# One extra wait of TensorE on its own signal in the expert loops of a macaron block

## Chip, cores and metric

The kernel runs on one core of a Trainium2 chip. The metric is the device time of one execution in microseconds (us), the median of several runs. The profile shows one further execution of the same program.

## What is computed

The block is a macaron layer: half a mixture-of-experts feed-forward, an attention layer, and the same feed-forward again with the same weights, on 8 sequences of 256 rows of 128 values (2048 rows).

```python
x = x + 0.5 * ffn(layernorm(x))
x = x + attn(layernorm(x))
x = x + 0.5 * ffn(layernorm(x))
```

The feed-forward, cut to what matters here (8 experts, 2 chosen for each row, D = 128, F = 512):

```python
h = einsum('td,edf->etf', xt, W1) + b1[:, None, :]
h = _layernorm(relu(h), g1, be1)
y = einsum('etf,efd->etd', h, W2) + b2[:, None, :]
y = _layernorm(relu(y), g2, be2)
out = einsum('te,etd->td', gate, y)
```

## The kernel before

Five engines run their own instruction streams and meet only in semaphores. The program has three stages: the first feed-forward (f1), attention (at), the second feed-forward (f2). In each feed-forward the kernel first finds each row's two experts and sorts the 4096 (row, expert) choices by expert into at most 39 tiles of 128 slots; all slots of a tile have one expert. The tiles are then worked in 20 pairs, numbered n = 0 to 19 (the last one has a single tile). This is the expert loop, and each stage has one. Pairs 0 and 1 and pairs 16 to 19 are written out; pairs 2 to 15 are a loop on every compute engine, with two pairs to an iteration (`Fori(1, PAIRS // 2 - 2)`). GpSimd's part is written out in full.

On TensorE one pair n is a `body` (L580), and it does four things in this order:

- `turn_h` (L561): eight transposes of the pair's two rectified hidden tiles `hh` (128 x 512 each; shown as `wide`) into banks 5 and 6 of PSUM, L567. The last one raises the signal `hTp`.
- `turn_x` (L544): transposes of the two gathered input tiles of pair n + 2 into bank 0, L549; the last one raises `xTp`.
- `hidden` (L552): the first product of pair n + 1. For each of its two tiles a small product puts the bias b1 into a bank (3 x 128 times 3 x 512, L557) and the W1 product is added to it (L558; each shows as two matmuls). The last one raises `h`.
- `second` (L570): the second product of pair n itself, eight W2 products (L576; sixteen matmuls), from `hT`, the copy of the transposes. The last one raises `A`. Ahead of it TensorE waits for `hTc` and `ya`.

ScalarE's `body` (L435) waits for `hTp`, copies banks 5 and 6 to `hT` (L439, raises `hTc`), copies bank 0 to `xT` (L410, after `xTp`), takes square roots (L421, L425), rectifies pair n + 1 after `h` (L417), and scales the finished rows (L432, raises `yf`). VectorE takes the statistics of the rectified tiles (L757), and in `y_part` waits for `A` and brings `second`'s result from bank 7 into `yy` (L772, raises `ya`), then takes its statistics. GpSimd gathers the input rows of pair n + 4 by indirect DMA after `xTp` of pair n + 2 (L304) and scatters the finished rows of pair n - 1 after `yf` (L311).

So `hTp`, `xTp`, `h` and `A` are signals that TensorE raises as matmuls end, and three engines wait for them. Semaphores count up: `hTp` of pair n is there when the count is n + 1.

Of the kernel before, what the change touches and what calls it, by code (L numbers as in the profile page):

```python
# [44 lines left out]
def experts(eng, eid, n, count):  # L45

    v = eng.value_load(eid[0:1, bass.ds(n, 1)], min_val=0, max_val=NE ** PACK - 1)
    return [(v >> (3 * k)) & (NE - 1) for k in range(count)]
# [29 lines left out]
def build(nc, x, Wq, Wk, Wv, Wo, lq1, lk1, lq2, lk2, Wr, br, W1, b1, g1, be1, W2, b2, g2, be2, out, stages=("f1", "at", "f2")):  # L78
    with ExitStack() as ctx:
# [400 lines left out]
        def moe_tensor(pe, S, first):  # L480
# [63 lines left out]
            def turn_x(m, i, u, k=2):  # L544
                if not (isinstance(m, int) and m == 0):
                    pe.wait_ge(S["xTc"], m)
                for j in range(k):
                    pe.wait_ge(S[f"xg{2 * u + j}"], i * 16 + 16)
                    last = pe.transpose(bank[0][:, j * P:j * P + P], xg[:, 2 * u + j, :], ident[:])  # L549
                last.then_inc(S["xTp"], 1)  # L550

            def hidden(m, u, es):  # L552
                pe.wait_ge(S["xTc"], m + 1)
                if not (isinstance(m, int) and m < 2):
                    pe.wait_ge(S["relu"], m - 1)
                for j, e in enumerate(es):
                    pe.matmul(bank[1 + 2 * u + j][:], ones16[0:3, :], b1p[:, bass.ds(e * FF, FF)], start=True, stop=False)  # L557
                    last = pe.matmul(bank[1 + 2 * u + j][:], xT[:, u, j, :], w1s[:, bass.ds(e * FF, FF)], start=False, stop=True)  # L558
                last.then_inc(S["h"], 1)

            def turn_h(n, u, k=2):  # L561
                pe.wait_ge(S["relu"], n + 1)
                if not (isinstance(n, int) and n == 0):
                    pe.wait_ge(S["hTc"], n)
                for j in range(k):
                    for c in range(FC):
                        last = pe.transpose(bank[5 + j][:, c * P:c * P + P], hh[:, u, j, c * P:(c + 1) * P], ident[:])  # L567
                last.then_inc(S["hTp"], 1)

            def second(n, u, es):  # L570
                pe.wait_ge(S["hTc"], n + 1)
                if not (isinstance(n, int) and n < 1):
                    pe.wait_ge(S["ya"], n)
                for j, e in enumerate(es):
                    for c in range(FC):
                        last = pe.matmul(bank[7][:, j * DIM:(j + 1) * DIM], hT[:, u, j, c * P:(c + 1) * P],  # L576
                                         w2c[:, bass.ds(e * (FC * DIM) + c * DIM, DIM)], start=(c == 0), stop=(c == FC - 1))
                last.then_inc(S["A"], 1)

            def body(n, i, u, e, kx=2, kh=2, k=2):  # L580

                turn_h(n, u, k)
                if kx:
                    turn_x(n + 2, i + 1, u, kx)
                if kh:
                    hidden(n + 1, 1 - u, e[2:2 + kh])
                second(n, u, e[0:k])

            def shared_bias(q):
# [5 lines left out]
            else:  # L595
                for m in range(2):
                    if m:
                        pe.wait_ge(S["xTc"], 1)
                    for j in range(2):
# [4 lines left out]
                        if m + j < 2:  # L604
                            keep_warm(3, 6)
            e = experts(pe, eid, 0, 6)
            hidden(0, 0, e[0:2])
            pe.wait_ge(s_w2c, 2)
            pe.wait_ge(s_b2c, 2)
            pe.wait_ge(S["gTc"], 1)  # L610
            for n in range(2):
                body(n, 0, n, e[2 * n:])
            with pe.Fori(1, PAIRS // 2 - 2) as i:
                e = experts(pe, eid, i * 4, 6)
                for u in range(2):
                    body(i * 2 + u, i, u, e[2 * u:])
            left = [min(2, max(0, SLOT_TILES - 2 * p)) for p in range(PAIRS + 2)]
            e = experts(pe, eid, 2 * PAIRS - 8, 7)
            pe.wait_ge(s_be2x, 1)
            for n in range(PAIRS - 4, PAIRS):  # L620
                if n == PAIRS - 1:
                    shared_bias(0)
                body(n, n // 2, n % 2, e[2 * (n - PAIRS + 4):], kx=left[n + 2], kh=left[n + 1], k=left[n])
# [869 lines left out]
```

## Time and profile before

| | |
|---|---|
| median of 3 runs | 552.53 us (552.4 to 554.83) |
| the profiled execution's own time | 553.52 us |
| its span in the profile | 551.3 us |
| TensorE matmul busy | 450.2 us, 82% of the span |
| VectorE, ScalarE, GpSimd busy | 68%, 50%, 40% |
| expert loop of f1, first transposes of a pair to the last W2 product | 55 to 176 us |
| expert loop of f2, the same | 412 to 528 us |

How to read it: the timeline of one engine gives for each merged group of instructions its start, its length, and in brackets how long the engine stood idle ahead of it and what ended that. "remote" there, and "another core or an unknown queue" in the chain of waits, mean that a semaphore ended the wait but that no instruction of the profile ended at that moment which would explain it. "issue" means that nothing the profile shows was waited for. The ends of matmuls are modelled.

### The profile page before, as it was taken

Reading aid. Unit: us, or ns where it says so; the run is one execution under the profiler, and the core shown is the slowest. Engines: PE = TensorE matmul, PEld = TensorE weight load, DVE = VectorE, ACT = ScalarE, POOL = GpSimd, SP = SyncE. Lnnn points to the kernel's source line nnn. Section 1 sums busy time; section 2 is a strip of 40 time slices with the busy share of each in tenths; the row PEclk is TensorE's granted clock in tenths of the full one; section 3 lists DMA queues with packets and bytes.
Section 4 is the critical chain, followed back from the end, with each engine's and each line's share of the span. In section 5 each row is a group of like instructions: output and inputs, shape, how many; then the busy total and the mean of one; then the engine's idle time right before and its main releaser. Section 6 shows DMA issues by size and latency. Waiting matters only on the chain.

```text
span 551.3 us, 11831 instructions
## 1 busy us (share of the span) xinstructions
PE 450.2 (82%) x3682; PEld 288.8 (52%) x3683; DVE 372.5 (68%) x1279; ACT 276.7 (50%) x547; POOL 222.4 (40%) x273
## 2 busy tenths in 40 slices
PE   7997998889998265888888887777989999999940
PEld 7752665556665144455455455454636665566620
DVE  4876465666677467868888877757735666666756
ACT  2582544555564244566666677462016555555520
POOL 8705365666543222042242221030054666665430
PEclk9587899999999567899999999996889999999985
DMA  8901011111110400000000000002011111112017
GB/s 232 293 1 38 20 45 43 38 38 43 40 32 26 141 27 2 1 1 2 2 0 0 0 2 2 2 1 77 0 39 30 43 43 43 43 40 41 28 53 202
DMA packets 24020, 24.17 MB, mean 44 GB/s; under 512 B 3817, under 2 KB 18801, under 8 KB 23986
## 3 DMA queue, kind: packets, MB, share of 16 engines
q1 hardware_dynamic: 18690, 12.95, 8.0%
q0 software_dynamic: 5296, 10.78, 7.3%
q8 instruction: 20, 0.33, 0.2%
q14 instruction: 14, 0.11, 0.1%
HBM read 15.43 MB, written 8.26 MB: 43 GB/s over the span
## 4 chain that ended last, share of the span: by engine, by line
PE 39%; DVE 16%; issue 14%; ACT 11%; another core or an unknown queue 8%; POOL 6%; DMA 4%; DVEq 1%; SPq 1%; ACTq 0%; POOLq 0%
PE bank L558 8%; PE bank L576 6%; PE bank L567 4%; DVE mx L1214 4%; POOL orr L883 3%; ACT wide L417 3%; PE bank L557 2%; DMA yk<-y_scratch 2%; PE bank L483 2%; PE bank L526 2%; ACT early L910 2%; PE bank L1003 2%; ACT hT L439 2%; PE bank L477 1%
## 5 line engine op out<-in xcount | busy, mean ns | idle before, releaser
L304 POOL DMA_INDIRECT xg<-xn_scratch,slot_u x78 | 75.8, 972 | 97.8 <-DVE slot_u L721 47.3
L311 POOL DMA_INDIRECT y_scratch<-yo,dest_u x78 | 77.5, 993 | 68.1 <-ACT yo L432 52.3
L576 PEld LDWEIGHTS bank<-w2c,hT 128*128 128x128 f32 x624 | 74.6, 192 | 37.6 <-issue 37.5
L576 PE MATMUL bank<-w2c,hT 128*128 x624 | 77.5, 277 | 14.4 <-ACT hT L439 13.9
L558 PE MATMUL bank<-w1s,xT 128*128 x156 | 89.1, 653 | 0.0
L439 ACT COPY hT<-bank 128x1024 f32<-128x1024 f32 (+1 forms) x40 | 39.6, 991 | 73.5 <-remote 45.4
L757 DVE BATCH_NORM_STATS2 st<-wide 128x6 f32<-128x512 f32 x78 | 50.3, 685 | 32.8 <-ACT wide L417 19.6
L1214 DVE TENSOR_REDUCE mx<-bank 128x4 f32<-128x1024 f32 (+1 forms) x48 | 58.6, 1223 | 16.8 <-PE bank L1034 16.2
L910 ACT ACTIVATE early<-bank 128x768 f32<-128x768 f32 x64 | 51.9, 814 | 31.1 <-PE bank L1054 30.3
L417 ACT ACTIVATE wide<-bank 128x1024 f32<-128x1024 f32 (+1 forms) x40 | 39.9, 997 | 11.7 <-issue 5.7
L567 PE MATMUL bank<-ident,wide 128*128 128x128 f32 x312 | 42.1, 278 | 3.4 <-issue 2.0
L772 DVE SCALAR_TENSOR_TENSOR yy<-bank,r,b2p 128x128 f32<-128x128 f32 x78 | 24.7, 351 | 25.5 <-remote 16.7
L877 POOL TENSOR_TENSOR ars<-ave,neg_half 128x2 f32<-128x2 f32 x8 | 5.6, 704 | 84.4 <-DVE ave L1176 84.4
L567 PEld LDWEIGHTS bank<-ident,wide 128*128 128x128 f32 x312 | 35.4, 143 | 7.9 <-issue 7.4
L902 ACT COPY wide<-bank 128x1024 bf16<-128x1024 bf16 x32 | 32.2, 1012 | 13.4 <-PE bank L1003 13.2
L883 POOL TENSOR_TENSOR orr<-oms,neg_half 128x16 f32<-128x16 f32 x7 | 20.4, 2907 | 40.5 <-DVE oms L1248 40.5
L558 PEld LDWEIGHTS bank<-w1s,xT 128*128 128x128 f32 x156 | 23.6, 191 | 17.9 <-issue 17.9
L557 PE MATMUL bank<-b1p,ones 3*128 x78 | 30.2, 387 | 1.4 <-ACT xT L410 1.4
L1025 PE MATMUL bank<-mrhs,mlhs 64*128 64x128 bf16 (+1 forms) x192 | 15.7, 242 | 18.0 <-DVE mx L1214 14.7
L432 ACT ACTIVATE yo<-yz,r 128x128 f32<-128x128 f32 x78 | 27.0, 393 | 3.8 <-DVE yz L795 3.2
L1046 PE MATMUL bank<-mxT,sel 64*128 64x384 bf16 x128 | 21.5, 333 | 7.4 <-ACT early L910 5.6
L425 ACT ACTIVATE sd<-mv,eps_c 128x2 f32<-128x2 f32 (+1 forms) x40 | 11.8, 296 | 31.1 <-issue 16.2
(273 smaller groups left out, 849.9 us busy)
## 6 DMA issues: line engine op xcount, KB each, us to landing
yk<-y_scratch SPq DMA_DIRECT2D x32, 128.0 KB, 2.3
w1s<-in_L_ffn_W_dram SPq DMA_DIRECT2D x1, 2048.0 KB, 15.7
xn_scratch<-xn SPq DMA_DIRECT2D x2, 1024.0 KB, 6.8
xg<-xn_scratch,slot_u POOLq DMA_INDIRECT x78
y_scratch<-yo,dest_u POOLq DMA_INDIRECT x78
out_dram<-xs SPq DMA_DIRECT2D x8, 128.0 KB, 2.0
g2b<-in_L_ffn_g_dram POOLq DMA_DIRECT2D x1, 512.0 KB, 5.6
early<-in_L_attn_Wq_dram SPq DMA_DIRECT2D x1, 64.0 KB, 8.7
```

Of the source, the lines that this page charges most:

```text
L304: pool.indirect_dma_start(out=xg[:, u, :], out_offset=None, in_=xn_dram, in_offset=bass.IndirectOffsetOnAxis(ap=slot_u[:, n:n + 1], axis=0 ...
L311: pool.indirect_dma_start(out=y_dram, out_offset=bass.IndirectOffsetOnAxis(ap=dest_u[:, 2 * p + j:2 * p + j + 1], axis=0), in_=yo[:, p % 2 ...
L417: act.activation(hh[:, u, 0:k, :], banks[:, 1 + 2 * u:1 + 2 * u + k, :], ACT.Relu).then_inc(S["relu"], 1)
L439: act.copy(hT[:, u, 0:k, :], banks[:, 5:5 + k, :]).then_inc(S["hTc"], 1)
L557: pe.matmul(bank[1 + 2 * u + j][:], ones16[0:3, :], b1p[:, bass.ds(e * FF, FF)], start=True, stop=False)
L558: last = pe.matmul(bank[1 + 2 * u + j][:], xT[:, u, j, :], w1s[:, bass.ds(e * FF, FF)], start=False, stop=True)
L567: last = pe.transpose(bank[5 + j][:, c * P:c * P + P], hh[:, u, j, c * P:(c + 1) * P], ident[:])
L576: last = pe.matmul(bank[7][:, j * DIM:(j + 1) * DIM], hT[:, u, j, c * P:(c + 1) * P], w2c[:, bass.ds(e * (FC * DIM) + c * DIM, DIM)], star ...
L757: last = dve.bn_stats(st1[:, u, j, :], hh[:, u, j, :])
L883: pool.tensor_tensor(orr[:], oms[:], neg_half[:, 0:2 * HEADS], ALU.pow).then_inc(A["rms"], 1)
L910: act.activation(prob[:, g], quad[:, low:low + 2, 0:3 * P], ACT.Exp).then_inc(A["prob"], 1)
L1214: dve.tensor_reduce(mx[:, c:c + 2 * per].rearrange("p (a q) -> p q a", q=2), quad[:, low:low + 2, :].rearrange("p q (a e) -> p q a e", a=p ...
```

## The change

`hidden` gets one more argument. In each of the 19 `body` calls of a stage that have a next pair, TensorE waits once for the count of `hTp` that its own transposes of this same `body` raise. The wait stands after the first bias product and ahead of the first W1 product. `hidden(0, 0, ...)`, ahead of the loop, is as before. No other line changes.

```diff
-            def hidden(m, u, es):
+            def hidden(m, u, es, turned=None):
                 pe.wait_ge(S["xTc"], m + 1)
                 if not (isinstance(m, int) and m < 2):
                     pe.wait_ge(S["relu"], m - 1)
                 for j, e in enumerate(es):
                     pe.matmul(bank[1 + 2 * u + j][:], ones16[0:3, :], b1p[:, bass.ds(e * FF, FF)], start=True, stop=False)
+                    if turned is not None and j == 0:
+                        pe.wait_ge(S["hTp"], turned)
                     last = pe.matmul(bank[1 + 2 * u + j][:], xT[:, u, j, :], w1s[:, bass.ds(e * FF, FF)], start=False, stop=True)
                 last.then_inc(S["h"], 1)
...
                 if kh:
-                    hidden(n + 1, 1 - u, e[2:2 + kh])
+                    hidden(n + 1, 1 - u, e[2:2 + kh], turned=n + 1)
                 second(n, u, e[0:k])
```

On TensorE, in the second pair of a loop iteration of f1, from the bias product of the first tile to the W1 product of the second. "ISA" is the instruction of TensorE's sequencer that works out the address of the expert's weights. Before:

```order
L557 MATMUL bank<-b1p,ones 128x512
L558 ISA
L558 MATMUL bank<-w1s,xT 128x512
L557 REGISTER_ALU x2
L557 ISA
L557 MATMUL bank<-b1p,ones 128x512
L558 ISA
L558 MATMUL bank<-w1s,xT 128x512
```

And with the change, the same place:

```order
L557 MATMUL bank<-b1p,ones 128x512
L560 ISA [waits f1_hTp]
L560 MATMUL bank<-w1s,xT 128x512
L557 REGISTER_ALU x2
L557 ISA
L557 MATMUL bank<-b1p,ones 128x512
L560 ISA
L560 MATMUL bank<-w1s,xT 128x512
```

Nothing has moved; the sequencer's address instruction of the first W1 product now carries the wait, so the sequencer hands out nothing behind it until `hTp` is there. Lines from L557 on stand two lower in the changed kernel (L558 is L560, L567 is L569, L576 is L578).

## Rows read from the trace of the kernel before

**Rows 1.** Page, busy shares; chain that ended last; one group of instructions.
```profile
PE 450.2 (82%) x3682; PEld 288.8 (52%) x3683; DVE 372.5 (68%) x1279; ACT 276.7 (50%) x547; POOL 222.4 (40%) x273
...
PE 39%; DVE 16%; issue 14%; ACT 11%; another core or an unknown queue 8%; POOL 6%; DMA 4%; DVEq 1%; SPq 1%; ACTq 0%; POOLq 0%
...
L439 ACT COPY hT<-bank 128x1024 f32<-128x1024 f32 (+1 forms) x40 | 39.6, 991 | 73.5 <-remote 45.4
```

**Rows 2.** Waits of ScalarE and TensorE: us in total, times, longest us.
```profile
ACT hT L439 <- remote: 45.4, 12, 4.1
...
ACT hT L439 <- PE bank L567: 23.9, 25, 2.3
...
PE bank L576 <- ACT hT L439: 13.9, 14, 1.4
```

**Rows 3.** TensorE's timeline, f1, pairs 8 and 9: start us, length us, what.
```profile
105.50 1.04 PE L567 MATMUL bank<-ident,wide 128*128 128x128 f32 x8
106.38 0.38 PE L549 MATMUL bank<-ident,xg 128*128 128x128 f32 x2
106.69 0.39 PE L557 MATMUL bank<-b1p,ones 3*128 x1
107.01 1.12 PE L558 MATMUL bank<-w1s,xT 128*128 x2
108.06 0.39 PE L557 MATMUL bank<-b1p,ones 3*128 x1
108.38 1.12 PE L558 MATMUL bank<-w1s,xT 128*128 x2
110.84 2.05 PE L576 MATMUL bank<-w2c,hT 128*128 x16 [1.33 <-ACT hT L439]
112.72 1.09 PE L567 MATMUL bank<-ident,wide 128*128 128x128 f32 x8
...
114.28 1.12 PE L558 MATMUL bank<-w1s,xT 128*128 x2
...
116.62 1.95 PE L576 MATMUL bank<-w2c,hT 128*128 x16
```

**Rows 4.** Timeline of all engines, f1, pair 8, around the end of the W1 products.
```profile
109.60 1.01 ACT L439 COPY hT<-bank 128x1024 f32<-128x1024 f32 x1 [4.07 <-remote]
109.66 0.63 DVE L772 SCALAR_TENSOR_TENSOR yy<-bank,r,b2p 128x128 f32<-128x128 f32 x2 [1.85 <-remote]
109.80 0.98 POOL L304 DMA_INDIRECT xg<-xn_scratch,slot_u  x1 [1.54 <-remote]
```

**Rows 5.** ScalarE's timeline, f1: the copy of pair 9 and of pair 16.
```profile
113.85 1.01 ACT L439 COPY hT<-bank 128x1024 f32<-128x1024 f32 x1 [0.44 <-PE bank L567]
...
158.19 1.01 ACT L439 COPY hT<-bank 128x1024 f32<-128x1024 f32 x1 [1.05 <-PE bank L567]
```

**Rows 6.** TensorE's timeline: transposes of pairs 2, 3, 16 (f1) and 2, 16 (f2).
```profile
68.21 1.04 PE L567 MATMUL bank<-ident,wide 128*128 128x128 f32 x8
...
73.84 1.04 PE L567 MATMUL bank<-ident,wide 128*128 128x128 f32 x8
...
157.12 1.04 PE L567 MATMUL bank<-ident,wide 128*128 128x128 f32 x8
...
423.02 1.04 PE L567 MATMUL bank<-ident,wide 128*128 128x128 f32 x8
...
509.45 1.04 PE L567 MATMUL bank<-ident,wide 128*128 128x128 f32 x8
```

**Rows 7.** Stretches of pairs 3 to 15 (f1), 2 to 15 (f2): length, busy, PEclk, DMA.
```profile
73.84:157.12 83.28, 75.18 (x418) 48.61 (x417) 52.73 (x222) 44.56 (x93) 50.28 (x51) 1.00 0.15 41
...
423.02:509.45 86.43, 81.10 (x450) 52.37 (x449) 56.18 (x239) 46.71 (x99) 54.33 (x55) 1.00 0.16 42
```

**Rows 8.** Timelines of TensorE and ScalarE, f2, pair 5: last W1 product, the copy.
```profile
444.06 1.13 PE L558 MATMUL bank<-w1s,xT 128*128 x2
...
444.48 1.01 ACT L439 COPY hT<-bank 128x1024 f32<-128x1024 f32 x1 [3.15 <-remote]
```

## Prediction

> **What bounds the kernel now.** I read the page first: TensorE is the busiest engine, and the chain that ended last spends 39% of the span on it. But the same chain has 8%, some 44 us, under "another core or an unknown queue" on a program of one core, and the group of the hT copy stands idle 45.4 us for a "remote" releaser [rows 1]. Next I read the waits: ScalarE's copy waits 12 times for "remote", 45.4 us in all and up to 4.1 us each, and 25 times for the transposes themselves, 23.9 us; TensorE then loses 13.9 us in 14 waits for the copy [rows 2]. So in 12 of 40 pairs the copy starts long after the transposes that it needs.
>
> The timeline shows what that is. In pair 8 of f1 the transposes start at 105.50 and end at 106.54. The copy starts at 109.60. TensorE meanwhile goes on without a gap: the other transposes, bias, W1, bias, W1, until 109.50, and then stands 1.33 us until W2 can begin at 110.84 [rows 3, 4]. In pair 9 the transposes end at 113.81 and the copy starts at 113.85, 0.04 later [rows 3, 5]. Three engines come free together in pair 8, each from a wait for another signal of TensorE: ScalarE at 109.60 (`hTp`), VectorE at 109.66 (`A` of pair 7, whose W2 ran ahead of the transposes of pair 8 and so ended before 106.54), GpSimd at 109.80 (`xTp`, due at 106.76) [rows 4]. So it is not the receivers that are late. TensorE's signals are held back, and come out in a bunch 0.10 us after TensorE has nothing left to run.
>
> What the held signals cost in all is read from the pace. Undisturbed, a pair takes 73.84 - 68.21 = 5.63 us. From pair 3 to pair 16 of f1 there are 13 pairs in 157.12 - 73.84 = 83.28 us, where 13 x 5.63 = 73.2; from pair 2 to 16 of f2 there are 14 in 509.45 - 423.02 = 86.43, where 14 x 5.63 = 78.8 [rows 6]. The excess is 10.1 + 7.6 = **17.7 us**. That is the most that the change can give. The granted clock is 1.00 in both stretches, the 2.4 GHz level, with the stalls in them [rows 7], so no clock is at stake.
>
> **The change, part by part.** It adds no matmul, no DMA and no instruction; it hangs a wait on one address instruction of TensorE's sequencer, 19 times a stage, 38 in all. Queued behind it is all that TensorE does for the rest of the pair: both W1 products, the second bias, then W2; behind those wait ScalarE's rectifying (`h`) and through it the next pair's transposes. Ahead of it stand the pair's transposes, `turn_x` and one bias product.
>
> *Pairs whose signal is in time.* The copy of pair 9 starts at 113.85, so `hTp` is there then; W1 starts at 114.28 [rows 3, 5]. From the end of a copy (109.60 + 1.01 = 110.61) to the first matmul that waited for it (110.84) pass 0.23 us [rows 3, 4]. I take that as TensorE's price from signal to matmul: 113.85 + 0.23 = 114.08, and 0.20 us are left. Cost nothing; the cover is `turn_x` and the bias product. In the last pairs `turn_x` is shorter or missing; a lost 0.2 us there is a bound I carry but don't add, since four pairs make under 1 us.
>
> *Pairs whose signal is held.* Here TensorE runs dry behind the bias product, at 106.69 + 0.39 = 107.08, where before it began W1 at 107.01 [rows 3]. If running dry is what lets the signals go, they come 0.10 us later, as at 109.50 to 109.60, and W1 starts 0.23 us after that. The pair pays 0.07 + 0.10 + 0.23 = 0.40 us, and up to 0.10 more for the slower start of a pipe that stood (sixteen W2 matmuls take 2.05 us after the stall, 1.95 without [rows 3]): **0.50 us**. In return the copy runs from about 107.2 to 108.2, beside W1, and W2 follows W1 without a stall. VectorE gets `A` 2.4 us earlier, GpSimd `xTp` as much.
>
> *How many pairs are held.* Today twelve, and never one that follows a stall of TensorE: pair 9 comes after the stall of pair 8 and is in time [rows 3, 5]. Without stalls the pairs 3 to 15 are all candidates, 26 in two stages. Taking that the short stop clears the next pair as the long one does, every second one is held: 13 x 0.50 = 6.5 us. The ends are none (the sequencer now stops ahead of W1 and may never run far enough ahead) and all 26, 13.0 us.
>
> *Does TensorE get the pace back?* Beside 5.63 us a pair, VectorE is busy 52.73 / 13 = 4.1 us, ScalarE 3.4, GpSimd 3.9 [rows 7]. None is the next bound.
>
> The sum: -17.7 + 6.5 = **-11.2 us**. The profiled execution took 553.52 us, so 542.3; the median of the runs shown is 552.53, 1.0 lower, so **541.3 us**. With none held it is 552.5 - 17.7 = 534.8, with all held 552.5 - 4.7 = 547.8.
>
> A rule is to be weighed against this. The row says that the signal of transposes that ended at 106.54 was acted on at 109.60 [rows 3, 4]. The Trainium skill (Perfetto Trace Analysis, section Tensor Engine Instruction (MATMUL, LD_WEIGHTS)) says that PSUM acknowledges the written bytes and a matmul's semaphore update is pushed then, and that the profile's end is an estimate. By it `hTp` would be out by about 106.6 in every pair, and there would be nothing to let go. Pair 9 agrees with it, at 0.04 us; pair 8 differs by 3.06 us.
>
> **The rivals.**
>
> *The signal comes at its own time, whatever TensorE does: slower.* In f1 the bunch comes as TensorE runs dry, but in f2 it does not always: in pair 5 the copy starts at 444.48, while the last W1 product runs until 445.19 [rows 8]. So something else can end the hold. If the hold has its own clock, TensorE now stands behind the bias product until 109.60, starts W1 at 109.83, and W2 comes as long after W1 as in pair 9, 116.62 - 114.28 = 2.34 us, at 112.17 instead of 110.84 [rows 3]: 1.33 us more for each of 12 pairs, 16 us, **568.5 us**. The point from which it decides: a signal later than 110.84 - 2.34 - 0.23 = 108.27, 2.8 us after the transposes start, loses. For it speaks pair 5 of f2. Against it, that in pair 8 the end of the queue and the bunch are 0.10 us apart, and that in pair 5 the copy came before TensorE had run dry, not after: running dry is the latest point at which I see a hold end.
>
> *The signal is out and TensorE sees it at once: no change.* As a mechanism of this kernel: the hold lies between TensorE and the other engines, TensorE itself reads `hTp` at 106.6 and doesn't stop; the copy is as late as before. **552.5 us.** This is what the skill's rule just named would give. Against it: a count that TensorE reads is the one ScalarE reads. For it: nothing in the trace shows TensorE waiting for a signal of its own. It is also the case in which the change does not do what it says, make TensorE wait.
>
> **How the numbers follow.** The forecast, running dry ends a hold, gets 0.73; its own range is 534.8 to 547.8. No change gets 0.11, the hold with its own clock 0.14, and 0.02 goes to a wait that costs all 38 pairs something without a gain, slower too. About 0.5%, 2.8 us, is what a measurement of this kernel can tell from no change. So faster 0.73, same 0.11, slower 0.16. The range for 8 in 10 takes the forecast's ends and reaches over no change: 534 to 554; the slower cases lie outside.
>
> **What would show it.** Right: no copy waits for "remote" by more than a few tenths of a us; the chain's "another core or an unknown queue" falls from 8% to under 2%; TensorE's waits for the copy, 13.9 us, are nearly gone; in about half of the pairs 3 to 15 TensorE shows a gap of some 0.3 us between the bias and the first W1 product; those pairs take 6.1 us and the others 5.63. Wrong: gaps of 2 us or more ahead of the first W1 product (the hold has its own clock), or copies still 3 us late with TensorE running through (no change). A gap in every pair, those at the ends of the loops too, would make the price of the wait wrong, not the mechanism.

## The result, and the profile after

The changed kernel took **568.46 us** (median of 10 runs, 564.55 to 573.04) against 554.88 us of the kernel before (10 runs, 551.97 to 556.87): a ratio of 1.0242, 95% interval 1.0206 to 1.0277. It is 13.6 us slower; the forecast was 11.2 us faster, and the range 534 to 554 missed. Executions more than 1.5% above the fastest are left out of the ratio, and the profiled one shown here, 574.55 us, is among them, so it is read for its loops, and what it says of the clock is held against the other executions further down.

The page of after: the chain of work that ended last, by engine, and one of the costliest groups (busy, mean ns of one | idle time ahead of it and what ended that).

```profile
PE 56%; DVE 14%; issue 10%; ACT 6%; POOL 5%; DMA 4%; another core or an unknown queue 3%; SPq 0%; DVEq 0%; POOLq 0%; ACTq 0%
...
L560 PE MATMUL bank<-w1s,xT 128*128 x156 | 95.8, 698 | 16.4 <-remote 15.8
```

The chain now blames an unknown queue for 3% and not 8%, close to the "under 2%" that the forecast named as a sign of being right. But the wait has moved, not gone: TensorE stands idle 16.4 us ahead of the W1 product. The waits of after (us in total, times, longest; the transposes are now L569, W2 is L578) say how:

```profile
ACT hT L439 <- PE bank L569: 37.0, 31, 2.9
ACT hT L439 <- remote: 25.7, 7, 4.1
PE bank L560 <- remote: 15.8, 7, 2.6
PE bank L578 <- ACT hT L439: 1.5, 2, 0.8
```

Against [rows 2], TensorE's waits for the copy fell from 13.9 to 1.5 us, and in their place stand seven waits of TensorE for its own signal, 15.8 us, 1.9 to 2.6 us each; gaps of 2 us or more at this place were the prediction's own sign that a hold has its own clock. The copy still waits for "remote", up to 4.1 us, as before: the signal is as late as it was, only in 7 pairs and not in 12. One of the seven, in TensorE's timeline (start, length, in brackets the idle time ahead):

```profile
109.15 1.04 PE L569 MATMUL bank<-ident,wide 128*128 128x128 f32 x8
110.02 0.38 PE L549 MATMUL bank<-ident,xg 128*128 128x128 f32 x2
110.34 0.39 PE L557 MATMUL bank<-b1p,ones 3*128 x1
112.69 2.07 PE L560 MATMUL bank<-w1s,xT 128*128 x2 [1.97 <-remote]
114.69 0.60 PE L557 MATMUL bank<-b1p,ones 3*128 x1
115.23 2.08 PE L560 MATMUL bank<-w1s,xT 128*128 x2
117.10 3.02 PE L578 MATMUL bank<-w2c,hT 128*128 x16
```

and the same moment on ScalarE and on GpSimd:

```profile
112.66 1.01 ACT L439 COPY hT<-bank 128x1024 f32<-128x1024 f32 x1 [3.50 <-remote]
```

```profile
109.44 1.00 POOL L311 DMA_INDIRECT y_scratch<-yo,dest_u  x1 [0.76 <-issue]
110.75 1.00 POOL L311 DMA_INDIRECT y_scratch<-yo,dest_u  x1 [0.30 <-issue]
112.87 0.98 POOL L304 DMA_INDIRECT xg<-xn_scratch,slot_u  x1 [1.12 <-remote]
```

The transposes end at 110.19 and TensorE has nothing left to run from 110.73. The signal does not come 0.10 us later. It comes at 112.66, for ScalarE and TensorE alike, 0.91 us after GpSimd had done with issuing its last indirect DMA (110.75 + 1.00 = 111.75). And what follows is slow: W1 takes 2.07 us in place of 1.12, W2 3.02 in place of 1.95.

The windows show the stretches of [rows 7] first (pairs 3 to 15 of f1, 2 to 15 of f2; us, then busy time of each engine, and after POOL the granted clock), then the stretches behind five of the seven stalls:

```profile
76.39:164.53 88.14, 78.77 (x418) 51.63 (x417) 53.41 (x222) 44.46 (x93) 50.26 (x51) 0.94 0.14 38
436.11:530.33 94.22, 84.94 (x450) 56.02 (x449) 55.64 (x239) 46.52 (x98) 54.35 (x55) 0.95 0.15 38
...
112.69:119.40 6.71, 6.71 (x16) 3.74 (x17) 3.63 (x13) 3.35 (x7) 2.12 (x3) 0.50 0.07 20
...
143.20:146.70 3.50, 3.50 (x11) 2.38 (x11) 1.47 (x9) 1.77 (x5) 0.96 (x1) 0.51 0.15 37
447.00:450.40 3.40, 3.40 (x13) 2.59 (x12) 1.53 (x5) 1.60 (x3) 0.93 (x2) 0.50 0.23 39
467.50:470.90 3.40, 3.40 (x11) 2.36 (x12) 1.52 (x7) 1.90 (x4) 0.96 (x1) 0.50 0.14 39
494.80:498.20 3.40, 3.40 (x9) 2.11 (x9) 1.30 (x8) 1.57 (x5) 0.96 (x1) 0.50 0.15 39
```

The two stretches took 88.14 - 83.28 = 4.86 and 94.22 - 86.43 = 7.79 us more, 12.65 in all. (The two profiled executions lie 574.55 - 553.52 = 21.0 us apart; of the rest, 5.7 us lie between the two loops, where the change has no line, and 2.6 us ahead of pair 3 of f1.) Idle time of TensorE accounts for 5.2 of the 12.65 (88.14 - 78.77 = 9.37 where 8.10 stood before, and 9.28 where 5.33 stood). The other 7.4 us are the same matmuls, slower: the granted clock, 1.00 in both stretches before, was at its lower level, 0.50 (1.2 of 2.4 GHz), in five pieces of 20.4 us together, each behind a stall: one starts as TensorE goes on, the other four 1.2 to 1.7 us later.

### The profile page after: what moved, and what is told of

It reads as the page before. It is cut to its first block, busy times and chain, and to the rows that moved or that the text cites. A ratio compares the mean times of both kernels' runs of the same rounds, so it can differ in the third digit from the quotient of the medians.

```text
span 572.4 us, 11831 instructions
## 1 busy us (share of the span) xinstructions
PE 465.2 (81%) x3682; PEld 298.8 (52%) x3683; DVE 373.2 (65%) x1279; ACT 276.8 (48%) x547; POOL 222.4 (39%) x273
## 4 chain that ended last, share of the span: by engine, by line
PE 56%; DVE 14%; issue 10%; ACT 6%; POOL 5%; DMA 4%; another core or an unknown queue 3%; SPq 0%; DVEq 0%; POOLq 0%; ACTq 0%
PE bank L560 15%; PE bank L578 11%; PE bank L569 6%; PE bank L557 4%; DVE mx L1216 3%; POOL orr L885 3%; DMA yk<-y_scratch 2%; PE bank L526 2%; PE bank L483 2%; ACT early L912 2%; PE bank L1005 2%; PE bank L1130 1%; PE bank L549 1%; ACT wide L417 1%
## 5 line engine op out<-in xcount | busy, mean ns | idle before, releaser
L560 PE MATMUL bank<-w1s,xT 128*128 x156 | 95.8, 698 | 16.4 <-remote 15.8
L578 PEld LDWEIGHTS bank<-w2c,hT 128*128 128x128 f32 x624 | 82.0, 205 | 24.7 <-issue 24.7
L578 PE MATMUL bank<-w2c,hT 128*128 x624 | 82.2, 288 | 1.9 <-ACT hT L439 1.5
L569 PE MATMUL bank<-ident,wide 128*128 128x128 f32 x312 | 41.9, 278 | 4.7 <-ACT wide L417 4.1
L560 PEld LDWEIGHTS bank<-w1s,xT 128*128 128x128 f32 x156 | 24.7, 199 | 35.5 <-issue 35.5
L569 PEld LDWEIGHTS bank<-ident,wide 128*128 128x128 f32 x312 | 35.6, 143 | 9.4 <-issue 7.0
L885 POOL TENSOR_TENSOR orr<-oms,neg_half 128x16 f32<-128x16 f32 x7 | 20.4, 2908 | 43.8 <-DVE oms L1250 43.8
L557 PE MATMUL bank<-b1p,ones 3*128 x78 | 31.0, 397 | 1.3 <-ACT xT L410 1.3
L1027 PE MATMUL bank<-mrhs,mlhs 64*128 64x128 bf16 (+1 forms) x192 | 17.1, 261 | 17.3 <-DVE mx L1216 14.8
```

Of the source, the lines that this page charges most:

```text
L885: pool.tensor_tensor(orr[:], oms[:], neg_half[:, 0:2 * HEADS], ALU.pow).then_inc(A["rms"], 1)
```

## The experiments

Each kernel ran once unless a ratio is given; the kernel before, run beside it on the same chip, is named each time, since chips differ (550.9 to 560.1 us). Seven runs of the kernel before on one chip lie between 556.25 and 562.73 us, so single runs that differ by less than some 6 us say little by their times, and the traces decide.

### Is it TensorE's loop?

TensorE's hardware loop over the pairs is written out; nothing else changes.

```diff
-            with pe.Fori(1, PAIRS // 2 - 2) as i:
+            for i in range(1, PAIRS // 2 - 2):
```

> The kernel before with TensorE's loop over pairs 2 to 15 written out; nothing else is changed. If the hold of TensorE's signals comes from the loop of its sequencer (the jump back, register counts in the waits), no pair is held: ScalarE's copy has no wait for a remote releaser and the time is some 535 us. If the hold comes from what other engines or the DMAs do in pairs 3 to 15, the copy still waits about 12 times for some 45 us and the time stays within 1% of the kernel before.

Measured: 554.3 us beside 555.71. The waits of that kernel:

```profile
ACT hT L439 <- remote: 39.3, 10, 4.1
```

Ten waits, up to 4.1 us, where none would be left if the loop made them: the holds do not come from the loop.

### Whose traffic is it? Stores, then gathers, taken from GpSimd

In the first kernel SyncE stores each tile with a plain DMA, to rows in order and not to those that belong to them; in the second SyncE fetches fixed rows in place of the gathered ones, and GpSimd stores as before.

```diff
+            for p in range(PAIRS):
+                sp.wait_ge(S["yf"], p + 1)
+                for j in range(min(2, SLOT_TILES - 2 * p)):
+                    r = 1 + (2 * p + j) * P
+                    sp.dma_start(y_dram[r:r + P, :], yo[:, p % 2, j, :]).then_inc(S[f"yst{p % 2}"], 16)
...
-                pool.indirect_dma_start(out=y_dram, out_offset=bass.IndirectOffsetOnAxis(ap=dest_u[:, 2 * p + j:2 * p + j + 1], axis=0),
-                                        in_=yo[:, p % 2, j, :], in_offset=None).then_inc(S[f"yst{p % 2}"], 16)
```

```diff
+            def gather(n, u):
+                r = (n * P) % TOK
+                sp.dma_start(xg[:, u, :], xn_dram[r:r + P, :]).then_inc(S[f"xg{u}"], 16)
...
-                pool.indirect_dma_start(out=xg[:, u, :], out_offset=None, in_=xn_dram,
-                                        in_offset=bass.IndirectOffsetOnAxis(ap=slot_u[:, n:n + 1], axis=0)
-                                        ).then_inc(S[f"xg{u}"], 16)
```

> The kernel before with the finished rows stored by plain DMAs of SyncE to fixed rows instead of GpSimd's indirect DMA (the output is then not the reference's: rows land in the order of the slots). If GpSimd's stores hold TensorE's signals, the copy's remote waits go from 12 to none and the loops run at 5.63 us a pair, some 535 us. If they do not, the 12 waits stay and the time is within 1% of before.

> The kernel before with the input rows loaded by plain DMAs of SyncE from fixed rows instead of GpSimd's indirect gather (the output is then not the reference's: pairs work on other rows). If GpSimd's gathers hold TensorE's signals, the copy's remote waits go from 12 to none, some 535 us. If they do not, the waits stay and the time is within 1% of before.

Measured: 533.17 and 531.78 us beside 555.71. In both, all 40 copies wait for the transposes (36.9 and 37.0 us) and none for "remote". In the first the two stretches (71.58 and 411.77 are where its pairs 3 and 2 start) have TensorE busy without a gap:

```profile
ACT hT L442 <- PE bank L570: 36.9, 40, 1.6
```

```profile
71.58:144.84 73.26, 73.26 (x418) 49.02 (x417) 52.48 (x222) 44.55 (x93) 23.57 (x25) 1.00 0.19 46
```

```profile
411.77:490.48 78.71, 78.71 (x451) 52.70 (x450) 56.30 (x239) 47.31 (x99) 25.46 (x27) 1.00 0.18 46
```

So 10.0 and 7.7 us came back, where the prediction had read 10.1 and 7.6 from the pace: the size of the loss was right. But what makes it are GpSimd's indirect DMAs, and taking away either half of them ends it. (Both kernels give the work to SyncE as plain DMAs; plain DMAs issued by GpSimd were not tried.)

### Is the wait itself dear?

The wait is put behind the last W1 product, ahead of W2.

```diff
-                    if turned is not None and j == 0:
-                        pe.wait_ge(S["hTp"], turned)
...
                 last.then_inc(S["h"], 1)
+                if turned is not None:
+                    pe.wait_ge(S["hTp"], turned)
```

> The changed kernel with the wait put behind the last W1 product, ahead of second, which waits for the copy anyway. If the loss of the change is that W1 stands behind a signal that comes at its own time, this wait costs nothing: as the kernel before, within 1%, with 12 remote waits of the copy. If a wait of TensorE for its own signal as such costs, or lets signals go, the time moves by over 1%.

Measured: 552.48 us beside 555.71, with the waits of the kernel before:

```profile
ACT hT L439 <- remote: 46.2, 12, 4.1
...
PE bank L578 <- ACT hT L439: 14.2, 12, 1.4
```

The twelve late copies are there as before, and the two stretches take 83.11 and 86.93 us, within 0.5 us of [rows 7]: at this place the wait neither costs anything nor lets a signal go. Then the changed kernel, wait in its place, with SyncE's stores:

> The changed kernel, with GpSimd's 78 scattering stores replaced by plain DMAs of SyncE to rows in order (the output is then not the reference's), as in the run without GpSimd's stores, which took 533.17 us without the wait. If the wait costs nothing where no signal is held (0.20 us were left in pair 9), 532 to 535 us, and no idle time ahead of the first W1 product over 0.1 us. If a wait in time has a price of its own, 0.5 us in each of 38 pairs, 552 us.

Measured: 536.68 us beside 550.86, a little above what was expected. The group of the W1 product has no idle time, and both stretches (75.19 and 415.22: its pairs 3 and 2) take exactly as long as without the wait:

```profile
L563 PE MATMUL bank<-w1s,xT 128*128 x156 | 90.6, 664 | 0.0
```

```profile
53.68:63.94 10.26, 10.26 (x32) 6.52 (x33) 2.99 (x11) 3.89 (x5) 1.89 (x2) 0.52 0.06 14
75.19:148.45 73.26, 73.26 (x419) 49.02 (x418) 52.50 (x222) 44.59 (x93) 23.65 (x25) 1.00 0.19 46
```

```profile
415.22:493.93 78.71, 78.71 (x451) 52.70 (x450) 56.30 (x239) 47.35 (x99) 25.53 (x27) 1.00 0.18 46
```

A wait whose signal is in time costs nothing, 27 pairs over. What is above 533 lies elsewhere, and no run shows why the clock was low there: the first row is pair 0 of f1, in which TensorE is busy throughout, 10.26 us at a granted clock of 0.52; without the wait, on the other chip, that pair took 5.65 us at 1.00 (the row is of the kernel with SyncE's stores alone):

```profile
54.69:60.34 5.65, 5.65 (x33) 3.79 (x34) 1.94 (x6) 3.89 (x5) 1.89 (x2) 1.00 0.10 26
```

### What of GpSimd's work holds the signals?

On top of SyncE's stores, GpSimd gets something else to do in the place of each store: first a second gather into a spare buffer, then a computation of 1 us.

```diff
+            def again(n, u):
+                pool.indirect_dma_start(out=xg2[:, u, :], out_offset=None, in_=xn_dram,
+                                        in_offset=bass.IndirectOffsetOnAxis(ap=slot_u[:, n:n + 1], axis=0)
+                                        ).then_inc(S[f"xg{u}"], 16)
...
+                    for j in tiles[p + 4]:
+                        again(2 * p + 8 + j, 2 * (p % 2) + j)
```

```diff
-                pool.indirect_dma_start(out=y_dram, out_offset=bass.IndirectOffsetOnAxis(ap=dest_u[:, 2 * p + j:2 * p + j + 1], axis=0),
...
+                pool.tensor_tensor(fill[:, n, :], eps_c[:].to_broadcast([P, 4]), neg_half[:, 0:4], ALU.pow)
```

> As the kernel with SyncE's stores (533.17 us), but in the place of each store GpSimd gathers once more, the tile it has just gathered, into a spare buffer (the output is not the reference's; TensorE waits for both gathers). GpSimd then has four indirect DMAs a pair again, all of one kind. If it is their number, one every 1.3 us, that holds TensorE's signals, the hT copy waits for a remote releaser some 10 to 14 times, 3 to 4 us each, and the time is 547 to 558 us. If it takes gathers and scattering stores side by side, no such waits and 532 to 537 us.

> As the kernel with SyncE's stores (533.17 us), but in the place of each store GpSimd computes for about 1 us on its own data (a power on 128 x 4 values; the output is not the reference's). GpSimd is then as busy as before, with half of the DMAs. If it is GpSimd's being busy without a break that holds TensorE's signals, some 10 to 14 remote waits of the hT copy, 3 to 4 us each, and 547 to 558 us. If it takes indirect DMAs, no such waits and 532 to 537 us.

Measured: 554.89 and 534.4 us, both beside 550.86. With four gathers a pair the holds are back, twelve of them; in the other kernel GpSimd spent 80.1 us more on its computations, and all 40 copies wait for the transposes:

```profile
ACT hT L444 <- remote: 48.0, 12, 4.1
```

```profile
L320 POOL TENSOR_TENSOR fill<-eps_c,neg_half 128x4 f32<-128x4 f32 x78 | 80.1, 1034 | 62.8 <-ACT yo L440 62.8
```

```profile
ACT hT L447 <- PE bank L575: 37.0, 40, 2.1
```

It is neither GpSimd's being busy nor the mix of loads and stores. It is indirect DMAs, four to a pair. One more kernel makes only one of the two gathers again (three DMAs a pair), another makes both, but of 64 rows:

> As the run with four gathers a pair (48.0 us of remote waits of the hT copy in 12 waits, 554.89 us), but only one of the two gathers is made again, so GpSimd has three indirect DMAs in a pair, 3.8 us of its 5.6, and a break of some 1.8 us in each pair (output not the reference's). If signals are held only where GpSimd issues without a break for over 4 us, no remote wait of the hT copy over 1 us, and 532 to 538 us. If each indirect DMA adds its share, some six remote waits and 540 to 547 us.

> As the run with four gathers a pair (48.0 us of remote waits of the hT copy in 12 waits, 554.89 us), but the two that are made again fetch 64 rows in place of 128 (output not the reference's). Four indirect DMAs a pair, as there, with three quarters of the rows. If it is the number of indirect DMAs that counts, remote waits of 40 us or more and 547 to 558 us; if it is the time that GpSimd issues without a break, it has a break of 1 us or more in each pair, remote waits under 10 us in all, and 532 to 540 us.

Measured: 531.23 and 554.53 us, both beside 560.13. GpSimd's timeline and the waits of the first, then the waits and a group of the second:

```profile
105.31 0.94 POOL L315 DMA_INDIRECT xg<-xn_scratch,slot_u  x1 [2.82 <-ACT yo L436]
106.55 0.94 POOL L310 DMA_INDIRECT xg<-xn_scratch,slot_u  x1 [0.30 <-issue]
107.80 0.94 POOL L310 DMA_INDIRECT xg<-xn_scratch,slot_u  x1 [0.30 <-issue]
110.31 0.94 POOL L315 DMA_INDIRECT xg<-xn_scratch,slot_u  x1 [1.56 <-ACT yo L436]
```

```profile
ACT hT L443 <- PE bank L571: 35.2, 38, 2.1
```

```profile
ACT hT L444 <- remote: 48.5, 12, 5.2
```

```profile
L315 POOL DMA_INDIRECT xg<-xn_scratch,slot_u x62 | 56.0, 904 | 50.7 <-ACT yo L437 35.0 <-issue 15.8
```

Trains of three, 3.4 us long with breaks of 1.56 us or more, hold nothing: 38 copies wait for the transposes, the other two for the W2 product, none for "remote". The 64-row gathers did not separate what they were meant to: each keeps GpSimd 904 ns, hardly less than the 955 of 128 rows, so the train is as long and the holds stay. Whether the number of DMAs or the length of the train counts stays open here (the last kernel of the next section bears on it); the number of rows does not count.

### Does a break in the train let the signals go?

The kernel before, whose GpSimd waits once a pair until its last stores have landed; and the kernel before with one small computation in that place.

```diff
+                if p >= 2:
+                    pool.wait_ge(S[f"yst{p % 2}"], (p - p % 2) * 16)
                 if p + 4 < PAIRS:
```

```diff
+                if p >= 2:
...
+                    pool.tensor_tensor(fill[:, n:n + 1], eps_c[:], neg_half[:, 0:1], ALU.pow)
                 if p + 4 < PAIRS:
```

> The kernel before, whose GpSimd also waits, ahead of each pair's gathers, until its stores of the pair before have landed: the same DMAs, but never more than four in a row. If a train of indirect DMAs without a break is what holds TensorE's signals, the remote waits of the hT copy are gone or under 1 us each; GpSimd's own round of 4 x 1.3 us and about 1.2 us of landing, 6.4 us, then sets the pace of a pair, and the time is 545 to 565 us. If the holds do not hang on the length of a train, some 10 to 14 remote waits of 3 to 4 us stay on top of that, and it takes 565 to 585 us.

> The kernel before, with one small GpSimd computation (a power on 128 x 1 values) ahead of each pair's gathers, so that the train of its indirect DMAs is broken once a pair for about 0.9 us in place of the 1.5 us that waiting for the landing took. If a signal is held until about 1 us after the end of a train, breaks of 0.9 us set a pace of some 6.1 us a pair, against 6.3 on average before, and the time is 1 to 7 us below that of before. If such a break is too short to let the signals go, the holds stay, as before or worse: 0 to 10 us above.

Measured: the first 550.3 us beside 550.86. Its waits, a train of four on GpSimd, and the copy that follows:

```profile
ACT hT L441 <- remote: 26.2, 10, 3.1
```

```profile
108.94 0.97 POOL L304 DMA_INDIRECT xg<-xn_scratch,slot_u  x1 [1.53 <-DMA y_scratch<-yo,dest_u]
110.22 0.96 POOL L304 DMA_INDIRECT xg<-xn_scratch,slot_u  x1 [0.30 <-issue]
111.48 1.00 POOL L311 DMA_INDIRECT y_scratch<-yo,dest_u  x1 [0.30 <-issue]
112.79 1.00 POOL L311 DMA_INDIRECT y_scratch<-yo,dest_u  x1 [0.30 <-issue]
```

```profile
114.87 1.01 ACT L441 COPY hT<-bank 128x1024 f32<-128x1024 f32 x1 [2.62 <-remote]
```

The time lies in the 545 to 565 us of the theory, but its waits were to be gone or under 1 us each: they are shorter (26.2 us for 45.4), not gone, so a train of four, 4.9 us with breaks of 1.5 us, already holds signals. The copy starts 1.08 us after the train's last issue ended (113.79), as it starts 0.91 us after it in the changed kernel and 1.34 us after it in pair 8 of before (GpSimd stood from 109.80 - 1.54 = 108.26, the copy started at 109.60 [rows 4]). The traces of the nine kernels with holds have 100 such copies: 98 of them start 0.57 to 1.98 us after the end of GpSimd's last issue. Two do not, one within an issue of a train (in this kernel, at 426.75) and one 0.02 us after an issue (with the 64-row gathers, at 440.69). So a hold mostly ends in a break of GpSimd's DMAs, but what ends it is read from times that go together; no run changes that alone.

The second, the small computation, took **552.6 us** (4 runs) against 560.13 (7 runs of before): ratio 0.9898, interval 0.9829 to 0.9966: 1.0% less, the interval below 1 and every DMA of before kept. It does not remove the holds:

```profile
ACT hT L445 <- remote: 46.9, 13, 4.4
```

The pairs 3 to 15 of f1 take 81.83 us where they took 83.28, but those of f2 (2 to 15) 87.43 where they took 86.43 [rows 7]:

```profile
71.43:153.26 81.83, 74.67 (x419) 48.44 (x418) 52.48 (x222) 43.88 (x93) 58.87 (x65) 1.00 0.15 41
419.94:507.37 87.43, 81.58 (x450) 52.28 (x449) 56.11 (x239) 46.26 (x99) 63.47 (x69) 1.00 0.16 42
```

Together the loops take 169.26 us, 0.45 less than in the trace of before on another chip, so the trace does not show where the 7.5 us between the medians come from, and the theory of a quicker pace is not borne out in f2. The computation says something else: in f2 it leaves GpSimd's DMAs in trains of two, 2.3 us each, with breaks of 0.5 to 1.2 us, and seven of the 13 holds are there. So a train of four with 0.3 us between its DMAs is not needed; what the kernels with holds have in common is four indirect DMAs a pair.

### What does the wait's place cost?

The changed kernel with its wait one tile later, ahead of the second W1 product.

```diff
-                    if turned is not None and j == 0:
+                    if turned is not None and j == 1:
```

> The changed kernel with its wait one tile later, ahead of the second W1 product, so that one W1 product and a bias still run during a hold. Theory: a hold ends at its own time, some 3 us after the transposes end, and the wait costs what is queued behind it beyond the 1.0 us of the hT copy that W2 needs anyway. With one W1 product of 1.1 us behind it, that is about nothing: TensorE stands some 1.1 us in the middle of a held pair and not ahead of W2, the granted clock in the loops stays at 1.00, and the time is that of the kernel before, within 3 us. Rival: what costs is that TensorE waits ahead of a W1 product and its clock falls whenever it stands; then half-clock stretches follow the stalls here too, and it takes 6 to 14 us more than before.

Measured: 557.52 us beside 553.51, 4.0 more, between the theory's 3 us and the rival's 6, and less than two single runs can tell apart. Its waits and windows (pairs 3 to 15 of f1, 2 to 15 of f2, one piece of f1):

```profile
PE bank L560 <- remote: 12.2, 12, 1.4
```

```profile
73.05:156.96 83.91, 76.70 (x419) 49.93 (x418) 52.98 (x222) 44.52 (x93) 50.26 (x51) 0.98 0.15 40
423.91:513.51 89.60, 82.25 (x450) 52.19 (x449) 56.74 (x239) 46.54 (x99) 54.29 (x55) 1.00 0.15 40
109.28:113.67 4.39, 4.39 (x19) 3.47 (x20) 3.66 (x13) 3.35 (x7) 2.25 (x3) 0.61 0.09 30
```

The loops take 83.91 - 83.28 = 0.6 and 89.60 - 86.43 = 3.2 us more, 3.8 together; but those of the unrolled kernel, which has no such wait, take 84.32 and 88.71 us, 3.3 more. So with the wait behind both W1 products nothing is lost, with one product queued behind it nothing that stands clear of the kernels without the wait, with both (the change) 12.65. The clock fell behind one stall of twelve here, so the rival's fall at every stall did not come.

## Why the prediction was wrong

- **The step that failed: "If running dry is what lets the signals go, they come 0.10 us later".** It was the base of the 0.50 us for a held pair. TensorE ran dry in seven pairs and stood 1.9 to 2.6 us in each. The signals are held by GpSimd's indirect DMAs and come, as a rule, in a break of these, whatever TensorE does. The 0.10 us of pair 8 was a coincidence of two clocks: GpSimd's train ended 1.34 us before the copy started, and the rhythm of two pairs repeated it, with 1.29 to 1.38 us in the six held pairs of f1. The row against it stood in the prediction: in pair 5 of f2 the copy came before TensorE was dry [rows 8]. It was read as an exception, and it pointed the right way. GpSimd's row of that moment, which the prediction did not look at, has its last issue end at 444.76 - 0.86 = 443.90, 0.58 us ahead of the copy:

```profile
444.76 0.99 POOL L304 DMA_INDIRECT xg<-xn_scratch,slot_u  x1 [0.86 <-remote]
```

- **In the sum** both terms, -17.7 and +6.5, rested on that step. Against the prediction's undisturbed pace the stretches of after stand 88.14 - 73.2 = 14.9 and 94.22 - 78.8 = 15.4 us, 30.4 together where 6.5 were forecast: nothing of the 17.7 us came back, and 12.65 us were added.
- **"Three engines come free together ... the signals are held back"** was right, and so was the excess: 17.7 us were read from the pace, and 10.0 + 7.7 came back when half of GpSimd's indirect DMAs went. What the prediction didn't ask is what GpSimd itself did during a hold; its rows were read for its release alone.
- **"Pairs whose signal is in time: cost nothing"** was right: 73.26 and 78.71 us with and without the wait.
- **"13 held"**: 7 were, so the term had the wrong size as well as the wrong price. That a late TensorE also delays GpSimd's next DMAs, and so thins the trains, is a reason that was only argued; no run tried it.
- **"So no clock is at stake"** was wrong. It was read from stretches whose stalls before W2 left the granted clock at 1.00. Behind five of the seven new stalls it fell to 0.50, and 7.4 of the 12.65 us in the loops are slower matmuls.
- **The rule of the Trainium skill** (Perfetto Trace Analysis, section Tensor Engine Instruction (MATMUL, LD_WEIGHTS)) has the update of a matmul pushed once PSUM has acknowledged its bytes. In the seven pairs the count is acted on 2.4 to 3.1 us after the transposes ended, by ScalarE and by TensorE: pushed or not, it is not seen. What is between is not shown by any run.
- **The rival "the signal comes at its own time"** is what happened, and its 568.5 us lies beside the 568.46 measured, but partly by luck: it counted 12 pairs at 1.33 us, 16 us. There were 7, their additional idle time came to 5.2 us, and the fall of the clock, which it left out, to 7.4. Its point of decision was sound: a signal over 2.8 us after the transposes start loses, and in the seven it came 3.4 to 4.2 us after (in the pair shown 3.5, 109.15 to 112.66). That its price grows with the work queued behind the wait is shown between the two ends (nothing queued, both products queued), not for the place between.

The clock's share, 7.4 us, rests on the one profile of after, whose clock was lower between the loops too (0.87, where the trace of before has 0.89), and no run keeps the clock up during such a stall. That the clock is lower with the change in other executions too is on record: over the whole execution its mean is 0.891 to 0.908 in the eleven others of after, and 0.907 to 0.925 in the eleven of before. How many us of the 13.6 it makes there is not shown.

## What to carry to other kernels

A wait that an in-order engine does just ahead of its longest work exposes the whole delay of a signal; put it directly ahead of the first instruction that needs the data, with the other work in front of it. When signals of one engine arrive late and in a bunch, look first at what every other engine and queue did during the hold, and test the suspect by taking half of it away, before reading a cause from two events that end together: in a loop with a rhythm, a coincidence repeats. Here the thing to change is the density of GpSimd's indirect DMAs (three a pair hold nothing, four do), not TensorE.

## What the runs showed of the hardware

- Signals that TensorE raises were acted on up to about 3 us late in the kernels in which GpSimd issued four indirect DMAs a pair: four to six in a row with 0.3 us between them, and also twos with breaks of 0.5 to 1.2 us. Two a pair (breaks of 2.67 us or more) and three (3.4 us, breaks of 1.56 us or more) held none. In 98 of 100 held pairs the copy started 0.57 to 1.98 us after the end of the last issue. With GpSimd's computations in the place of two of the four nothing was held, and neither with SyncE's plain DMAs in their place.
- An indirect gather of 64 rows kept GpSimd 904 ns, one of 128 rows 955, in the same kernel.
- The granted clock fell to 0.50 behind five of the seven stalls of 1.9 to 2.6 us in the changed kernel. It did not behind one of the longest: at 86.19, W1 takes its usual 1.12 us after a stall of 2.60 us (row below). And in the kernel with the wait in the middle one stall of 1.28 us had a stretch at 0.61 behind it, where four others of f1, 1.31 to 1.36 us, had none, and the loop of f2 kept 1.00 through all of its stalls. The length of a stall alone did not tell.
- With the signal out, TensorE started W1 0.03 us after ScalarE started its copy (112.66 and 112.69), both held by the same signal; the prediction had taken 0.23 from the end of a copy to a matmul.

TensorE's timeline of the changed kernel, two holds ahead of the one shown above:

```profile
86.19 1.12 PE L560 MATMUL bank<-w1s,xT 128*128 x2 [2.60 <-remote]
```
